# Eight post-norm blocks on eight cores: second norms moved into the tails before them, another fp4 rounding, a reordered state-space head and end

**Trace summary.** How to read it: one execution, slowest core, us unless ns; L and a number is a source line. 1 busy time by engine, 2 the same in 40 slices (tenths; PEclk the granted TensorE clock), 3 DMA queues, 4 the chain that set the end, 5 groups by cost and what they waited for, 6 DMA issues and landing times. The chain is left out here.

```text
span 504.0 us, 6955 instructions; the slowest of 8 cores (499.9 to 504.0 us)
## 1 busy us (share of the span) xinstructions
PE 439.1 (87%) x2355; PEld 321.2 (64%) x2355; DVE 394.2 (78%) x778; ACT 240.4 (48%) x423; POOL 212.1 (42%) x198
## 2 busy tenths in 40 slices
PE   7979889879999998889999963988788999987883
PEld 5757657758888898767777721322256777756572
DVE  5897577677988864488888669999959888767893
ACT  2340955035355525177776257555407776250420
POOL 2783234244454432423553342777711565313221
PEclk9798989998999999999999975799999999997995
DMA  6730300400000000216220130000003220000000
GB/s 163 205 124 1 85 0 1 167 12 1 0 1 3 1 1 22 85 30 149 86 83 2 42 105 0 0 1 1 1 17 110 84 69 0 1 1 1 1 2 21
DMA packets 10876, 21.16 MB, mean 42 GB/s; under 512 B 3060, under 2 KB 5720, under 8 KB 10776
## 3 DMA queue, kind: packets, MB, share of 16 engines
q1 hardware_dynamic: 10376, 18.72, 12.1%
q0 software_dynamic: 320, 1.84, 1.6%
q10 hardware_dynamic: 144, 0.15, 0.1%
HBM read 20.44 MB, written 0.26 MB: 41 GB/s over the span
## 5 line engine op out<-in xcount | busy, mean ns | idle before, releaser
L1180 DVE TENSOR_TENSOR f_hl<-bank,f_hh 128x512 fp32r<-128x512 f32 x92 | 63.1, 689 | 4.1 <-ACT f_hh L918 1.7
L861 POOL TENSOR_TENSOR f_w_l<-f_w_in,f_w_h 128x1024 fp32r<-128x1024 f32 (+1 forms) x19 | 41.0, 2161 | 45.7 <-ACT f_w_h L887 45.7
L277 PE MATMUL bank<-still 128*128 128x256 bf16 x415 | 53.5, 286 | 2.3 <-PEq L251 1.2
L1171 DVE CAST f_hh<-bank 128x512 fp32r<-128x512 f32 x66 | 45.5, 690 | 11.4 <-ACT bank L909 6.6
L1832 POOL TENSOR_TENSOR m_hc<-m_h,m_cs 128x512 f32<-128x512 f32 x32 | 40.6, 1270 | 25.2 <-DVE m_h L1990 25.2
L277 PEld LDWEIGHTS bank<-still 128*128 128x128 bf16 x415 | 41.9, 103 | 10.4 <-issue 2.6
L874 POOL TENSOR_TENSOR f_acc<-f_acc,f_tmp 128x512 f32<-128x512 f32 x20 | 25.8, 1291 | 53.3 <-DVE f_tmp L1132 53.3
L1914 PE MATMUL bank<-m_hc,idF 128*128 128x512 f32 x64 | 38.5, 698 | 8.6 <-POOL m_hc L1832 8.5
L62 PE MATMUL bank<-f_hh,f_w_h 128*128 128x512 f32 x92 | 40.9, 445 | 4.3 <-DVE f_hl L1180 4.3
L1372 POOL TENSOR_TENSOR a_up_in<-a_up_in 128x256 f32<-128x256 f32 x32 | 24.0, 761 | 48.0 <-DVE a_up_in L1667 47.8
L909 ACT ACTIVATE bank<-bank 128x512 f32<-128x512 f32 x52 | 30.1, 584 | 24.2 <-PE bank L958 24.2
(11 more groups left out here) (389 smaller groups left out, 1133.5 us busy)
## 6 DMA issues: line engine op xcount, KB each, us to landing
f_w_in<-in_f_w SPq DMA_DIRECT2D x19, 512.0 KB, 3.6
a_up_in<-in_a_up SPq DMA_DIRECT2D x5, 512.0 KB, 8.7
f_w_in<-in_f_w SPq DMA_DIRECT2D x8, 256.0 KB, 4.7
m_sel<-in_m_sel POOLq DMA_DIRECT2D x1, 1024.0 KB, 8.8
f_sel<-in_f_sel POOLq DMA_DIRECT2D x3, 256.0 KB, 7.9
a_fw_in<-in_f_w SPq DMA_DIRECT2D x1, 576.0 KB, 3.8
a_cs<-in_a_cs SPq DMA_DIRECT2D x2, 256.0 KB, 7.9
a_wout<-in_a_wout SPq DMA_DIRECT2D x1, 512.0 KB, 11.5
```

What stands on the lines that cost most here:

```text
L277: self.nc.tensor.matmul(bank[:, 0:T], self.still[:, 0:P], self.still[:], start=True, stop=True)
L861: pool.tensor_tensor(w_l[:, e % WR, :], w_in[:, e % RAW, :], w_h[:, e % WR, :].bitcast(F32), ALU.subtract).then_inc(w_low, 1)
L1171: v.tensor_copy(hh[:, k % HR, :], hidden).then_inc(h_high, 1)
L1180: v.tensor_tensor(hl[:, k % HR, :], hidden, hh[:, k % HR, :].bitcast(F32), ALU.subtract).then_inc(h_split, 1)
```

**Old kernel.**

- time, median of 3 runs: 505.36 us (505.16 to 506.06)
- the profiled execution: 505.77 us
- its span, slowest core (core 1): 504.0 us; cores 499.9 to 504.0
- granted TensorE clock, mean of each core: 0.935 to 0.949
- PE (matmul) busy: 439.1 us, 87%
- DVE busy: 394.2 us, 78%
- ACT busy: 240.4 us, 48%
- POOL busy: 212.1 us, 42%

**Task.**

```python
# layer 1, "attention": its own layernorm of the already normed x, then latents
h = (x - mu) * rsqrt(var + 1e-5) * ln_scale + ln_bias
c_q = h @ w_down_q.T;  c_kv = h @ w_down_kv.T        # then rope, softmax, w_out
# layer 1, mixture of experts (2 shared, 8 routed with the best 2, sigmoid scores)
xn = x * rsqrt(mean(x * x) + eps) * g                # g_shared or g_routed
# layer 2, selective scan
x = silu(conv4(x) + conv_b);  delta = softplus(dt_lo @ dt_proj_w.T + dt_proj_b)
h = exp(delta * A) * h + (delta * x) * B;  y = h @ C   # 16 states, 256 steps
y = (y + D * x) * silu(z);  out = y @ out_proj_w.T
# layer 3, MLP with blockwise fp4 of x, h and all weights (blocks of 16)
scale = max(max(abs(xb)) / 6, 1e-12)
q = GRID[searchsorted(MID, abs(xb / scale))] * sign(xb) * scale
# GRID 0 .5 1 1.5 2 3 4 6, MID .25 .75 1.25 1.75 2.5 3.5 5
h = silu(q(x) @ q(w_gate).T) * (q(x) @ q(w_up).T);  out = q(h) @ q(w_down).T
```

**Patch.**

- A tail can compute a second norm of its rows from the same statistics (variance v: the second scale is (v (1 + e) + e e1)^-1/2, with e1 the first epsilon and e the second): f0's tails make a1's normed input, turned and split, and a1's tails make f1's, turned into a PSUM bank. The statistics, powers and turns at the start of a1 and f1 go. f1 sets its gates one place later, f0 takes the low part of its gates ahead of a cast; a1 loads ScalarE's sigmoid table near its end.
- fp4 rounding takes the exponent bits of the scaled value, makes 2^22 times 1.5 times its power of two (at least 1.5), adds and subtracts it, and multiplies by the scale; the sign stays with the value, so that the passes Abs and Sign on ScalarE and the product sign times scale on GpSimd go. This also holds for the weights in a1.
- m2: the first tap of the second half of the convolution is on ScalarE, relu on VectorE, the exp of A_log is earlier and in one, a one-element exp follows the ln, D x is a matmul with a diagonal into the readout's bank, the last product with C is on VectorE, and the output matmuls go by halves of the features. `keep_running` is added in its front.
- a3 ends in 16 `keep_running` matmuls, not 30. f3 rounds, turns and copies its hidden rows by token tile.

```diff
-    def __init__(self, prog, room, s, out_ps, turn_ps, gain=1):
+    def __init__(self, prog, room, s, out_ps, turn_ps, gain=1, next_eps=None, next_x=None):
...
     def dve_stats(self, dve, link):
         dve.wait_ge(self.y_ps, 1)
         y = self.out_ps.rearrange("p (c d) -> p c d", c=KC)
-        self.prog.norm_stats(link, y, self.st, self.mv, self.ve[:], KC, LN_EPS).then_inc(self.ve_done, 1)
+        ins = self.prog.norm_stats(link, y, self.st, self.mv, self.ve[:, 0:KC], KC, LN_EPS)
+        if self.next_eps is not None:
+            ins = self.nc.vector.tensor_scalar(self.ve[:, KC:], self.mv[:, :, 1], 1.0 + self.next_eps, self.next_eps * LN_EPS,
+                                               ALU.mult, ALU.add)
+        ins.then_inc(self.ve_done, 1)
...
+    def dve_next_norm(self, dve):
+
+        dve.wait_ge(self.rs_done, 1)
+        for t in range(KC):
+            m = self.nc.vector.tensor_scalar(self.next_x[:, t, :], self.out_ps[:, t * D:(t + 1) * D], self.mv[:, t, 0:1],
+                                             self.rs[:, KC + t:KC + t + 1], ALU.subtract, ALU.mult)
+        m.then_inc(self.next_done, 1)
...
-        self.nc.gpsimd.tensor_tensor(self.rs[:], self.ve[:], self.prog.mhalf[:, 0:KC], ALU.pow).then_inc(self.rs_done, 1)
+        self.nc.gpsimd.tensor_tensor(self.rs[:], self.ve[:], self.prog.mhalf[:, 0:self.n], ALU.pow).then_inc(self.rs_done, 1)
...
-    MAGIC = 1.5 * 2.0 ** 22
-    SPLIT = 2.0 ** 22 + 1.0
-    BELOW = 1.0 - 2.0 ** -24
+    SIXTH, SIXTH_UP = 11184811.0 / 2 ** 26, 11184812.0 / 2 ** 26
+    TINY = 1e-12
+    EXPONENT, HALF = 0x7F800000, 0x00400000
+    FAR = 2.0 ** 22
...
-    def act_sign(self, act, src, N, done):
-        act.activation(self.ab[:, 0:N], src, ACT.Abs).then_inc(done, 1)
-        act.activation(self.sg[:, 0:N], src, ACT.Sign).then_inc(done, 1)
-
-    def pool_signed_scale(self, pool, N, done):
-        pool.tensor_tensor(self.blocks(self.ss[:, 0:N]), self.blocks(self.sg[:, 0:N]), self.wide(self.sc, N),
-                           ALU.mult).then_inc(done, 1)
-
-    def dve_scale(self, link, src, N, scale_done):
+    def dve_scale(self, link, src, N):
         v, B = self.nc.vector, N // self.BL
         link(v.tensor_reduce(self.am[:, 0:B], self.blocks(src), AX.X, ALU.max, apply_absolute_value=True))
-        link(v.tensor_scalar(self.sc[:, 0:B], self.am[:, 0:B], 1.0 / 6.0, 1e-12, ALU.mult, ALU.max))
-        scale_done(v.reciprocal(self.rsc[:, 0:B], self.sc[:, 0:B]))
-
-    def dve_scaled(self, link, N, between=idle):
-        v = self.nc.vector
-        v_, u_ = self.v[:, 0:N], self.u[:, 0:N]
-        link(v.tensor_tensor(self.blocks(v_), self.blocks(self.ab[:, 0:N]), self.wide(self.rsc, N), ALU.mult))
-        between(v)
-        link(v.tensor_scalar(u_, v_, self.BELOW, 1.0, ALU.mult, ALU.max))
-
-    def dve_parts(self, link, N):
-        v = self.nc.vector
-        v.tensor_scalar(self.r[:, 0:N], self.v[:, 0:N], self.BELOW, self.MAGIC, ALU.mult, ALU.add)
-        link(v.scalar_tensor_tensor(self.w[:, 0:N], self.u[:, 0:N], self.SPLIT, self.u[:, 0:N], ALU.mult, ALU.subtract))
-
-    def dve_sum(self, link, N):
-        v = self.nc.vector
-        u_, w_, r_ = self.u[:, 0:N], self.w[:, 0:N], self.r[:, 0:N]
-        link(v.scalar_tensor_tensor(w_, u_, self.SPLIT, w_, ALU.mult, ALU.subtract))
-        link(v.scalar_tensor_tensor(r_, r_, self.MAGIC + 1.0, w_, ALU.min, ALU.add))
-
-    def dve_rounded(self, out, N, view=lambda t: t):
-        return self.nc.vector.scalar_tensor_tensor(out, view(self.r[:, 0:N]), self.MAGIC + 1.0, view(self.ss[:, 0:N]),
-                                                   ALU.subtract, ALU.mult)
+        v.tensor_scalar(self.sc[:, 0:B], self.am[:, 0:B], self.SIXTH, self.TINY, ALU.mult, ALU.max)
+        link(v.tensor_scalar(self.up[:, 0:B], self.am[:, 0:B], self.SIXTH_UP, self.TINY, ALU.mult, ALU.max))
+        link(v.reciprocal(self.rsc[:, 0:B], self.up[:, 0:B]))
+
+    def dve_scaled(self, link, src, N):
+        link(self.nc.vector.tensor_tensor(self.blocks(self.v[:, 0:N]), self.blocks(src), self.wide(self.rsc, N), ALU.mult))
+
+    def dve_far(self, link, N):
+        v, far = self.nc.vector, self.far[:, 0:N]
+        link(v.tensor_scalar(far.bitcast(I32), self.v[:, 0:N].bitcast(I32), self.EXPONENT, self.HALF,
+                             ALU.bitwise_and, ALU.bitwise_or))
+        link(v.tensor_scalar(far, far, 1.5, self.FAR, ALU.max, ALU.mult))
+
+    def dve_code(self, link, N):
+        v, far, r = self.nc.vector, self.far[:, 0:N], self.r[:, 0:N]
+        link(v.tensor_tensor(r, self.v[:, 0:N], far, ALU.add))
+        link(v.tensor_tensor(r, r, far, ALU.subtract))
+
+    def dve_rounded(self, out, lo, hi):
+        b = slice(lo // self.BL, hi // self.BL)
+        return self.nc.vector.tensor_tensor(self.blocks(out), self.blocks(self.r[:, lo:hi]),
+                                            self.sc[:, b].unsqueeze(2).broadcast_to([P, b.stop - b.start, self.BL]), ALU.mult)
...
-        GT = 5 if router == "mlp" else 4
+        GT = {"mlp": 5, "sigmoid": 5, "logits": 4}[router]
...
-                    pool.wait_ge(sse, 1)
-                    pool.tensor_tensor(rs[:], ve[:], self.mhalf[:, 0:NTILE], ALU.pow).then_inc(rrs, 1)
...
+                def rms_high(g):
+                    if g:
+                        act.wait_ge(rl_done, g)
+                    act.activation(RH[:, g, :], ps[bG][:], ACT.Copy, scale=gains[:, g:g + 1]).then_inc(rh_done, 1)
+
+                if rms:
+                    rms_high(0)
...
+                    if rms and k == 3:
+                        rms_high(1)
...
+                    if latent:
+                        act.wait_ge(tail[s].xt_ps, 1)
+                        act.activation(self.XH[:, s * T:(s + 1) * T], act_turn[s][:, 0:T], ACT.Identity, bias=self.latent_ln[:, 1:2],
+                                       scale=self.latent_ln[:, 0:1]).then_inc(tail[s].xh_kept, 1)
...
-                if rms:
-                    self.keep_running(ps[bO[1]], 20)
-                    pe.wait_ge(rn_done, 1)
-                    for t in range(NTILE):
-                        m = nc.tensor.transpose(ps[bG][:, t * P:(t + 1) * P], xn[:, t, :], self.idF[:])
-                    m.then_inc(rnt_ps, 1)
-                    self.keep_running(ps[bO[1]], 5)
...
+                    if rms and k == LAG:
+                        self.keep_running(ps[bO[1]], 6)
...
+                self.keep_running(ps[bH[0]], 16)
+                for s in range(S):
+                    if latent:
+                        if s:
+                            self.keep_running(ps[bH[0]], 6)
+                        pe.wait_ge(tail[s].next_done, 1)
+                        for bank in (act_turn[s], dve_turn[s]):
+                            for t in range(KC):
+                                m = nc.tensor.transpose(bank[:, t * P:(t + 1) * P], tail[s].next_x[:, t, :], self.idF[:])
+                        m.then_inc(tail[s].xt_ps, 1)
+                    else:
                         tail[s].pe(pe)
-                self.keep_running(ps[bH[0]], 8 if turned else 18)
+                self.keep_running(ps[bH[0]], 15 if latent else 8)
...
-                    link(self.norm_stats(link, self.X, st, mv, ve[:], NTILE, 1.1920929e-07))
-
-                    link(v.tensor_tensor(st[:, :, 0], mv[:, :, 0], mv[:, :, 0], ALU.mult))
-                    v.tensor_tensor(ve[:], ve[:], st[:, :, 0], ALU.add).then_inc(sse, 1)
+                    rms_low(0)
...
-                    dve.wait_ge(rrs, 1)
-                    for t in range(NTILE):
-                        m = v.tensor_scalar(xn[:, t, :], self.X[:, t, :], rs[:, t:t + 1], None, ALU.mult)
-                    m.then_inc(rn_done, 1)
                 choose_first()
-                if rms:
-                    rms_low(0)
                 if router != "mlp":
                     choose_second()
-                if rms:
-                    set_gates()
                 for k in range(NU):
                     hidden = ps[bH[k % HP]][:]
+                    if router == "mlp" and k == GT:
+                        low_gates()
...
-                    if k == {"mlp": 1, "logits": 0, "sigmoid": -1}[router]:
+                    if k == {"mlp": 1, "logits": 0, "sigmoid": 0}[router]:
...
+                def latent_in(s):
+                    dve.wait_ge(tail[s].xt_ps, 1)
+                    link(v.tensor_scalar(hf[s][:], dve_turn[s][:, 0:T], self.latent_ln[:, 0:1], self.latent_ln[:, 1:2],
+                                         ALU.mult, ALU.add))
+                    dve.wait_ge(tail[s].xh_kept, 1)
+                    v.tensor_tensor(self.XL[:, s * T:(s + 1) * T], hf[s][:], self.XH[:, s * T:(s + 1) * T].bitcast(F32),
+                                    ALU.subtract)
+
+                if latent:
+                    tail[0].dve_next_norm(dve)
+                    tail[0].dve_norm(dve)
+                    tail[1].dve_next_norm(dve)
+                    latent_in(0)
+                    tail[1].dve_norm(dve)
```

(215 more changed lines are left out.)

90 lines of the change are left out of this document (25 added, 65 removed).

**Effect.** Change in run time: -4.0%.

| | before | after |
|---|---|---|
| time, median | 505.71 us (505.16 to 506.33) | 485.76 us |
| ratio to before | | 0.960, 95% interval 0.9583 to 0.9617 |
| span of the slowest core | 504.0 us | 483.3 us |
| granted clock, mean of each core | 0.935 to 0.949 | 0.950 to 0.967 |

The kernel is 19.95 us faster. A slow execution of after (516.36 us; one die at a lower clock, 0.83 to 0.87) is left out of the ratio.

The account below looks back on a forecast made before the run. The prediction took the kernel to be bound, where changed, by short serial chains with TensorE waiting. Its terms summed to 22.1 us, from 505.4 to 483.3; with 1 us given back, 484.3 us, range 479.5 to 490.

Parts of the forecast that it names:

- Norm moved into the tail ahead of the latent attention: Front of the latent attention: 6.0 us from first statistics to first projection become about 3.3 us in the tail; gain 2.7 us.
- The same ahead of the second mixture: Front of the second mixture: with X turned ahead, the first hidden matmul starts near 212, not 215.24; gain 3.2 us.
- the microsecond given back for passes in the tails: Stage tails: 1 us given back for added passes, moving the forecast from 483.3 to 484.3 us.
- Head of the state-space stage: Before the first decay exponential: tap on ScalarE, relu off it, warm TensorE and early exp tables save about 5 us.
- End of the state-space stage: After the scans: last product moved from GpSimd to VectorE and D put on TensorE save 2.4 us.
- 14 idle matmuls fewer before the last stage: Ahead of the last stage: 16 idle matmuls in place of 30, which run 5.50 us at half clock, free 2.5 us.
- Rounding: Last stage: one wide pass fewer per tensor and no 1.59 us pass; with both inputs 3.8 us.
- halved turns: Last stage: halved turns replace a serial chain ending in 2.93 us of matmuls; 2.5 us.
- The way to the other side, half clock in the bulk: Matmul-bound mixtures and attention: TensorE drops to half clock, ending near 507 us; chance of slower 0.02.

**Why the prediction was right on the time, and where its sum was wrong.**

The forecast was 484.3 us in 479.5 to 490; measured were 485.8 us, ratio 0.960. Its mechanism, that what is cut from the serial chains between stages comes off the end, is borne out. That the time came out as near as 1.5 us is in part luck: a missing term and one term set far too high nearly cancel.

**Main cause, as shown.** The kernel is 20 us faster because serial chains at the seams between stages got shorter; no stage's bulk did, except for one wait in the first mixture. With each part alone put back, the kernel lost 6.8 us (fp4 rounding, halved turns and the 14 idle matmuls of the last two seams), 5.2 us (second norms), 3.5 us (state-space stage) and 1.9 us (place of the gates), 17.4 us of 20.2 by the ratios. The other 2.8 us are no more than the uncertainty of the four differences, 0.8 us or more on each ratio. A part of the gain is TensorE's clock: 1.5 us in the first mixture, and up to 1.3 us in the last matmuls of the last stage.

1. *Norm moved into the tail ahead of the latent attention: 2.7 us.* The way from the tail's statistics to the first projection went from 9.73 to 6.95 us, 2.8 us. Right.
2. *The same ahead of the second mixture: 3.2 us.* The front went from 8.92 to 4.69 us, 4.2 us. Of that, 1.25 us are the six VectorE passes that set the gates; they left the front for a place behind the first cast, and that was not in the sum. The rest, 3.0 us, is what was forecast. Of the microsecond given back for passes in the tails, 0.5 us was found in the latent attention, from its first projection to the next router. There the second norm costs 1.0 us (109.46 us with the norms put back, 110.44 with them moved), and the cheaper rounding of the fp4 weights returns 0.6 (111.05 us with the rounding put back).
3. *Head of the state-space stage: 5 us.* This step failed: 2.5 us on five cores and 1.2 on three. It counted what ScalarE and TensorE save and took relu's 1.25 us off the path. ScalarE's first logarithm does come 3.6 us sooner (18.65 us behind the stage's start before, 15.02 after). But relu went to VectorE, where it takes 1.41 us for both halves, and VectorE then has no gap up to the first scan: 8.6 us of passes from relu on, and 9.5 us on the late cores with the two passes ahead of it. With relu back on ScalarE the head took 20.83 us on every core, against 20.91 or 22.1 with relu on VectorE, and the time was not told apart (485.4 us): without relu VectorE's chain is 1.4 us shorter and done in time even where it starts late. Moving relu bought nothing. With 12 idle matmuls left out, the first logarithm came 0.7 us sooner on four cores, and the first scan still not before 20.9 us. By the traces it is GpSimd that holds the start of VectorE's chain: it makes the low part of the next mixture's weights, and in the kernel after and its five variants with this order, on all 48 cores, one small VectorE pass ends just behind GpSimd's passes, 12.3 to 12.6 us behind the stage's start. On the five cores at 20.9 us this is the pass directly ahead of relu (0.41 us, 0.18 where it is free). On the three at 22.1 a small input of the next mixture landed later, its cast is the pass that is held, and two more passes stand between it and relu, which starts 1.2 us later. Which cores are late is chance: with the same head, the kernel with the gates put back had four of eight at 22.1 us, the one with the norms put back one, and others in between. No run moved GpSimd's passes.
4. *End of the state-space stage: 2.4 us.* From the first scan to the next router 65.5 us became 63.3, 2.2 us. But only 1.6 us of it are the end: from the last four readouts to the router 10.9 us became 9.3, on every core. The other 0.6 us lie in the scans, which take 51.4 or about 52 us, by the core, in both kernels. So the term was right in kind and 0.8 us too high.
5. *14 idle matmuls fewer before the last stage: 2.5 us.* 2.2 us in the median, 1.9 on the slowest core. The forecast took 5.50 us for 30 idle matmuls at half clock; but on the slowest core TensorE was back at full clock for the last 1.3 us of them, and leaving 14 out took mostly such. There the remaining 16 still take 3.62 us, at half clock, and still end later than the stage's own passes.
6. *Rounding 3.8 us, halved turns 2.5 us.* The last stage went from 33.62 to 27.39 us, 6.2 us for 6.3. The sum is right; its parts are 3.3 us of rounding (25.4 to 22.06 us on every core, from the first pass to the end of the last rounding) and, from there to the last statistics, 1.2 us on the one core that kept full clock before and 2.2 to 3.1 us on the others. What is beyond 1.2 us is mostly clock: before, the last 12 matmuls took up to 2.93 us at half clock; after, 1.60 us on every core. That is why the stage differed from 31.9 to 33.9 us over the cores before and takes 27.4 on all after. The two parts were put back together only; the split is read from the traces.
7. *Missing: the gates of the first mixture.* The sum had nothing for the low part of the gates taken ahead of a cast. The first mixture went from 38.53 to 35.69 us, and with this place alone put back it took 38.50. TensorE's wait for the gates falls from 1.75 to 0.43 us, which is 1.3 us, and TensorE no longer drops to half clock behind it, which is 1.5 us: the one core that kept its clock with the place put back took 37.00 us.
8. *The way to the other side, half clock in the bulk:* it did not come; the mean granted clock of the cores rose from between 0.935 and 0.949 to between 0.950 and 0.967.

On the slowest core the head fell 3.8 us short of the sum, the first mixture gave 2.9 us that were not in it, and the second mixture's front 1.0 us more than forecast.

The clock's part in point 7 agrees with what the Trainium skill says in "Trainium Architecture — The Big Picture", section "What this means for kernel authors": TensorE runs at 1.2 or 2.4 GHz depending on recent activity. Here the matmul behind the 1.75 us wait took 0.63 us, the one behind the 0.43 us wait 0.39 us.

**What to carry to other kernels.**

When a pass moves from one engine to another on a chain of several, add up the passes that the receiving engine has between its last gap and the chain's end, and look at what stands ahead in its queue and at what runs beside it on GpSimd. On TensorE, inside a matmul-bound stage, a wait of 1.75 us in place of 0.43 cost 1.3 us and on most cores 1.5 us more by the clock, so a 0.7 us pass that releases TensorE went ahead of passes that released nothing yet. The fronts made of small dependent passes gave back about what their rows priced: 2.8 us for 2.7, and 3.0 for 3.2. When idle matmuls are left out, price those that go, at the clock they ran at.

**What the runs showed of the hardware.**

- A cast of 128x8 took 1.12 and 1.63 us on VectorE in the head, and a cast of 128x1024 2.62 us where the same one took 0.68 just before (timelines above, and the first row here). GpSimd's rows beside after's:

```profile
284.38 0.68 DVE L776 CAST f_w_h<-f_w_in 128x1024 fp32r<-128x1024 f32 x1
...
285.16 2.34 POOL L784 TENSOR_TENSOR f_w_l<-f_w_in,f_w_h 128x1024 fp32r<-128x1024 f32 x1 [4.86 <-DVE f_w_h L776]
288.13 2.34 POOL L784 TENSOR_TENSOR f_w_l<-f_w_in,f_w_h 128x1024 fp32r<-128x1024 f32 x1 [0.63 <-DVE f_w_h L776]
```

  The 128x1024 cast starts within GpSimd's first pass (285.16 to 287.50) and ends 0.55 us behind it (288.05). The 128x8 cast starts within the second (288.13 to 290.47) and ends at 290.75, behind the memset that GpSimd runs next (290.41 to 290.72). This agrees with the Trainium skill, "SBUF — State Buffer", section "Who interferes with whom": of VectorE in a two-port mode and GpSimd, whichever comes second is blocked for the whole instruction. It is read from the trace; no run moved GpSimd's passes.
- In the six kernels with the new head, on all 48 cores, either this 128x8 cast or the 128x32 sign pass of VectorE ends 0.01 to 0.05 us behind GpSimd's memset, whenever it started; the sign pass took 0.18 us where it stood clear of GpSimd and up to 1.15 us where it did not.
- The clock behind one and the same wait is not the same on all cores: with the gates put back, the stage took 38.5 us on seven cores, which went to half clock behind a 1.75 us wait, and 37.0 on one, which did not.
- Bitwise and and or on int32 in one VectorE pass over 128x704 took 0.53 us, as the float pass with two scalars beside it.
